# The next image's input load moves from SyncE's DMA queue to ScalarE's

## The diff under test

The four transfers that load the next image are issued by ACT at its place in the written order, with the same two waits, and no longer by SP. The load of image 0 stays with SP. The step `A load` keeps its place in the order.

```diff
+        def load_x(eng, im):
+            x = A["x"][im.i]
+            for k, (a, b) in enumerate(((0, HT + 2), (HT + 2, HR + 2))):
+                u, v = max(a, 1), min(b, HR + 1)
+                eng.dma_start(xpad[0:CH, u:b, 1:W + 1], x[:, u - 1:b - 1, :]).then_inc(x_in[k], 16)
+                eng.dma_start(xpad[CH:P, a:v, 1:W + 1], x[:, HR - 1 + a:HR - 1 + v, :]).then_inc(x_in[k], 16)
...
-            def load_x(im):
...
-            load_x(Image(0, 0, 0))
+            load_x(sp, Image(0, 0, 0))
...
-            def load_next(im):
-                if isinstance(im.i, int) and im.i == IMAGES - 1:
-                    return
-                bank_a.full(sp, im, "conv", CHUNKS - 1)
-                sp.wait_ge(regrouped, RG * im.i + RG)
-                load_x(before(im, -1))
...
-            slots(sp, {"load": load_next, "wi": wi, "e2": e2, "out": store}, first={"prepare": prepare},
+            slots(sp, {"wi": wi, "e2": e2, "out": store}, first={"prepare": prepare},
...
+            def load_next(im):
+                if im.i == IMAGES - 1:
+                    return
+                bank_a.full(act, im, "conv", CHUNKS - 1)
+                act.wait_ge(regrouped, RG * im.i + RG)
+                load_x(act, before(im, -1))
...
-            slots(act, {"conv": conv, "patches": patches, "involve": involve, "zt": zt, "logits": logits,
+            slots(act, {"load": load_next, "conv": conv, "patches": patches, "involve": involve, "zt": zt, "logits": logits,
```

## The program it belongs to

```python
def tok(x):                       # per image
    y = relu(batchnorm(conv1_w @ x + conv1_b))
    wdyn = conv2_w @ y + conv2_b                      # 9 taps per pixel
    return einsum('bckhw,bkhw->bchw', unfold3x3(x), wdyn)
h = tok(x)
h = h + attn(layernorm(h))        # layernorm, q/k softmax, kv, MLP with gelu
f = layernorm(h)
u = relu(f @ Wi.T + bi)
for l in range(2):                # routed expert + shared expert + residual
    u = relu(shared_l(u) + routed_l(u, route_id) + u)
out = h + u @ Wo.T + bo
```

## Where the time went without the edit

| | before |
|---|---|
| median of 3 runs | 801.46 us (795.96 to 801.78) |
| profiled execution | 801.76 us, span 799.9 us |
| busy share | PE 85%, DVE 77%, ACT 67%, POOL 56% |
| chain that ended last | DVE 37%, PE 32%, ACT 11%, POOL 8%, issue 6%, DMA 3%, SP's queue 3% |
| mean granted TensorE clock | 0.931 of full speed |
| an x load, four transfers | 288, 272, 256 and 240 KB |

### Profiler output for the unedited kernel

How to read it: one execution, slowest core, us unless ns; L and a number is a source line. 1 busy time by engine, 2 the same in 40 slices (tenths; PEclk the granted TensorE clock), 3 DMA queues, 4 the chain that set the end, 5 groups by cost and what they waited for, 6 DMA issues and landing times.

```text
span 799.9 us, 16905 instructions
## 1 busy us (share of the span) xinstructions
PE 675.9 (85%) x6201; PEld 469.0 (59%) x6201; DVE 615.6 (77%) x1495; ACT 533.4 (67%) x912; POOL 446.0 (56%) x650
## 2 busy tenths in 40 slices
PE   2869674887499989998999899989999979988887
PEld 0556552666376667764776477657766655464434
DVE  6776887897899859985998689885998788685221
ACT  0224313584669867986788687876798778889853
POOL 0075449638963976198708971697439952732200
PEclk9779777997699999999999999999999999999999
DMA  6242046004000331004300430052000200030132
GB/s 85 63 55 58 1 87 74 1 2 76 0 2 9 59 63 35 2 21 69 73 2 15 75 74 2 8 82 53 21 9 25 57 20 14 22 74 14 38 75 66
DMA packets 60982, 31.68 MB, mean 40 GB/s; under 512 B 42660, under 2 KB 55780, under 8 KB 60900
## 3 DMA queue, kind: packets, MB, share of 16 engines
q1 hardware_dynamic: 59424, 30.59, 20.5%
q10 hardware_dynamic: 1476, 0.01, 0.1%
HBM read 20.09 MB, written 10.50 MB: 38 GB/s over the span
## 4 chain that ended last, share of the span: by engine, by line
DVE 37%; PE 32%; ACT 11%; POOL 8%; issue 6%; DMA 3%; SPq 3%; ACTq 0%; DVEq 0%; POOLq 0%
PE psum L1202 6%; DVE ge_lo L939 5%; DVE bn L824 5%; PE psum L1190 5%; PE psum L1195 4%; ACT normed L597 4%; DVE wide L818 3%; DMA ew<-expert_w 3%; POOL st L491 2%; DVE kmx L840 2%; DVE kmx L873 2%; PE psum L1047 2%; DVE qrow L866 2%; DVE y L801 2%; DVE xrun L814 2%
## 5 line engine op out<-in xcount | busy, mean ns | idle before, releaser
L491 POOL TENSOR_TENSOR st<-st,neg_half 128x16 f32<-128x16 f32 x48 | 143.0, 2979 | 3.8
L481 POOL TENSOR_TENSOR st<-bn 128x16 f32<-128x16 f32 x48 | 19.5, 407 | 194.7 <-DVE bn L824 194.1
L610 ACT ACTIVATE gelu<-psum,b_col 128x512 f32<-128x512 f32 x128 | 87.2, 684 | 39.6 <-PE psum L1163 39.0
L939 DVE TENSOR_TENSOR ge_lo<-gelu,ge_hi 128x1024 f16<-128x1024 f32 x64 | 87.9, 1385 | 5.9 <-ACT ge_hi L615 5.5
L959 DVE TENSOR_TENSOR h<-psum,h 128x512 f32<-128x512 f32 x32 | 22.1, 689 | 88.8 <-PE psum L1202 88.6
L597 ACT ACTIVATE normed<-h,st 128x64 f32<-128x64 f32 x256 | 86.4, 428 | 0.0
L1190 PE MATMUL psum<-hid_a,ew 128*128 128x512 f32 x128 | 71.6, 656 | 11.4 <-DMA ew<-expert_w 10.0
L615 ACT ACTIVATE ge_hi<-gelu 128x1024 f16<-128x1024 f32 x64 | 67.6, 1057 | 5.9
L1195 PE MATMUL psum<-hid_b,ew 128*128 128x512 f32 x128 | 69.2, 637 | 0.7 <-ACT hid_a L619 0.5
L824 DVE BATCH_NORM_STATS2 bn<-h 128x6 f32<-128x64 f32 x512 | 69.3, 209 | 0.0
L1202 PEld LDWEIGHTS psum<-fo_w,hid_c 128*128 128x128 f32 x512 | 61.7, 192 | 0.9
(11 more groups left out here) (208 smaller groups left out, 1879.9 us busy)
## 6 DMA issues: line engine op xcount, KB each, us to landing
ew<-expert_w SPq DMA_DIRECT2D x64, 129.0 KB, 2.1
out<-h SPq DMA_DIRECT2D x64, 128.0 KB, 2.4
xpad<-in_x SPq DMA_DIRECT2D x8, 288.0 KB, 5.8
xpad<-in_x SPq DMA_DIRECT2D x8, 272.0 KB, 4.5
xpad<-in_x SPq DMA_DIRECT2D x8, 256.0 KB, 6.8
expert_w<-sp SPq DMA_DIRECT2D x2, 1024.0 KB, 11.7
xpad<-in_x SPq DMA_DIRECT2D x8, 240.0 KB, 6.8
z3T<-in_constants SPq DMA_DIRECT2D x1, 134.0 KB
```

Source lines behind the costliest of these rows:

```text
L491: link(pool.tensor_tensor(s[:, 7, :], s[:, 6, :], neg_half[:, 0:HT], ALU.pow))
L610: act.activation(gelu[:, u % 2, f, :], psum[:, b, :], ACT.Gelu, bias=b1_col[:, f:f + 1]).then_inc(freed[b], 1)
L939: dve.tensor_tensor(ge_lo[:, u % 3, :, :], gelu[:, u % 2, :, :], ge_hi[:, u % 3, :, :], ALU.subtract).then_inc(ge_low, 1)
```

## Expected

It took the loop of ACT eviction, SP weight fetch and TensorE product to bind the four steady stages. A loss of 4.1 - 2.5 = 1.6 us a stage, 6 to 7 in four, gave 801.5 + 6.5 = 808 us, range 796 to 815.

## On the chip

Faster: a run takes 0.57% less time than it did.

| | before | after |
|---|---|---|
| median | 800.83 us (793.26 to 803.8, 20 runs) | 795.33 us (788.87 to 799.65, 20 runs) |
| ratio | | 0.9943, 95% interval 0.9923 to 0.9963 |
| profiled execution, span | 801.76 us, 799.9 us | 798.27 us, 796.5 us |
| chain: SP's queue, DMA, ACT's queue | 3%, 3%, 0% | 0%, 2%, 2% |
| mean granted TensorE clock | 0.931 | 0.929 |

The change made the kernel faster by 0.57%. The profiled execution of after lies 3 us above its median, so the two traces differ by 3.4 us where the medians differ by 5.5.

A forecast was written before the change was run, and what follows sets the result against it.

The forecast's parts named there:

- ACT's later work slides by the 4.1 us of four issues: Four steady stages: ACT's issues cost what SP's cost, delaying its evictions and the next fetch; loss 1.6 us a stage.
- what the wait costs: TensorE's wait for expert weights, 2.52 us in the stage shown, 9.7 us in four, all the change could remove there.
- the filling slots: Stages that fill the pipeline: ACT has more idle time there, so nothing was added for its issues.
- The loop that binds: Four steady stages: ACT evicts an expert product, freeing an ew slot; SP fetches the next weights into it; TensorE multiplies.
- The way to the other side: If ACT issues all four in well under 1 us, most of the 9.7 us goes, giving about 793 us.
- the class with the largest chance: Whole kernel: a change within 1%, chance 0.5, against 0.1 for faster and 0.4 for slower by over 1%.

## Afterwards

### Why the prediction was wrong

**The main cause.** The kernel became faster because x is now issued before the last three expert-weight fetches of a stage, 5.6 us earlier in the stage shown, and because ACT could issue it without stopping its data path. Before, SP issued x in front of the last two fetches; the fetch for the seventh product then took 4.4 to 5.1 us to land beside x, against 2.0 to 3.0 us after, and in the stage shown went out 0.7 us later; no run separated these two. TensorE waited 9.7 us for weights in the four stages that have both an x load and expert work; after, 0.2 us. From the start of the sixteen LayerNorm activations to the first store the stage went from a mean of 28.07 to 24.18 us. That the earlier issue does it, and not the other queue, is shown by leaving x on SP and issuing it one expert step earlier: 790.96 us against 799.40, and stretches of 24.0 us.

**The step that failed: ACT's later work slides by the 4.1 us of four issues.** The prediction took ACT for one in-order worker, whose evictions come after the issues. The size of the issue time was right (4.49 us in the trace), but ACT's sequencer issued x while its data path still had nine LayerNorm activations and two evictions to run, and the next eviction started only 0.20 us late. Making ACT wait for its own eviction first, with the change otherwise as it was, took that overlap away: ACT idled 4.45 us, the stage took 30.6 us in the mean of four and the kernel 808.66, ratio 1.0108. The predicted 808 was thus close to the time of a kernel whose sequencer does not run ahead, though in part by luck: there a stage lost 2.6 us, where the prediction had 1.6. The Trainium skill, page "Advanced Engine Details and Errata", section Sequencer and Instruction Queues, describes this: the sequencer pushes engine instructions into a queue and goes on reading. The trace agrees with that, with 0.20 against 4.45 us of idle time.

**A term that was too small: what the wait costs.** The prediction priced the loss to weights at 2.5 us a stage, 9.7 in all, and took this for all that the change could remove. The wait also cost clock. Behind it the granted TensorE clock had a mean of 0.64 over the next 4.7 us in the stage shown, and the products from the seventh first-layer one to the end of the involution took 4.62 to 4.66 us in each of the four; without the wait they take 3.06 us at a granted clock of 1.00. 2.3 us less before the seventh product and 1.6 behind it make the 3.9 us a stage.

**A term that was left out: slot 0.** The prediction added nothing for the filling slots, since ACT has more idle time in them. In slots 1 and 2 this held. In slot 0 it did not: with nothing queued on ACT, the four issues stood in front of an eviction that TensorE waited 2.96 us for. With image 1's load alone moved to ACT the kernel took 803.42 us, ratio 1.0055 (1.0018 to 1.0093), and with image 1's load alone back on SP 791.34 us. The traces show 2.2 to 2.4 us of it directly: from the x issue to stage B's first transposes it is 7.00 or 7.01 us in the three kernels in which SP issues this load, and 9.18 to 9.45 us in the three in which ACT does. Beyond that the traces scatter too much to show it: the first LayerNorm activation of slot 3 starts at 265.5, 267.6 and 267.3 us in the former and at 274.2, 271.8 and 266.7 us in the latter.

**Where the rest of the 15.5 us went.** About 1.0 us is given back in each of slots 5 to 7: the DVE subtraction of the MLP's low half took 2.27 us there instead of 1.23. In slot 5 of after it starts while GpSimd's 1.90 us subtraction runs and ends 1.09 us after that one; in before GpSimd's had ended at 391.04 us when the one on DVE began at 391.26. After:

```profile
392.05 1.90 POOL L498 TENSOR_TENSOR zn<-h,st 128x1024 f32<-128x1024 f32 x1
...
392.77 2.27 DVE L939 TENSOR_TENSOR ge_lo<-gelu,ge_hi 128x1024 f16<-128x1024 f32 x1
```

The 2.27 us appear at this point in the traces in which the stage got shorter, and not in that of before. The Trainium skill, page "SBUF — State Buffer", section "SBUF: two separate sides", says that DVE and GpSimd share a port pair that one instruction holds to its end; these rows agree with it, but no run took the overlap away, so this is argued and not shown. Another 6 us of the traces' difference lies before the first expert stage, beyond the 2.4 us of slot 0. Part of it is TensorE's clock: 64 products of slot 1 took 7.04 us at a granted clock of 0.50 in the trace after and 3.92 us at 1.00 in that before. The same 7.04 us also occurs where x stayed on SP and the filling slots are unchanged, and 3.97 us where ACT issues x in slot 0, so this varies between executions. Whether the change makes it likelier stays open.

**What was right.** The loop that binds, eviction to fetch to product, and that x stood in it. The way to the other side that the prediction gave, fetches that no longer stand behind x, with 793 us, is what happened, for another reason than the one given: it asked for issues of well under 1 us in all, and they took 4.49; and it blamed the issuing, where the longer landing beside x cost the fetch more. That 793 lies close to the measured 795.33 us is luck: it knows neither the 15.5 us that the stages gained nor what the rest of the kernel gave back. The same balance left the change within 1%, the class with the largest chance.

### What to carry to other kernels

Price a transfer's issue on a computing engine by what that engine's data path has queued when its sequencer reaches it: beneath eleven queued activations and evictions 4.49 us of issue cost 0.20 us, behind a semaphore wait 4.28 us cost 4.45. Before moving a load to another queue, try moving it in the order of the old one: four issues taken out from in front of two urgent fetches gave 3.9 us a stage on ACT's queue and 4.1 on SP's. Look at the landing time of an urgent fetch too, not only at when it is issued: beside 1 MB of x it was 5.1 us instead of 2.0. When a wait of TensorE goes, look at the granted clock behind it, which here was worth another 1.6 us for a wait of 2.5.

### What the runs showed of the hardware

- Issuing is not short on either engine: in the stage shown the four x transfers of 240 to 288 KB took 4.1 us on SP and 4.5 us on ACT; over slots 0 to 6 of the two traces it was 3.6 to 4.9 us, but for one load on SP of 12.1 us, in slot 1. The Trainium skill, page "DMA: Bandwidth & Descriptors", section "Issuing engines are not separate DMA queues", says that several issuing engines only save the time to initiate a transfer; with the two queues giving the same stage (24.0 and 24.2 us) the runs agree.
- The first weight fetch of 129 KB behind the issue of x took 4.4 to 5.1 us to land in the four stages of before, with x on the same queue, and 4.2 to 4.3 us in those of after, with x on the other. With x on SP and issued one expert step earlier, the fetches behind it took 1.9 to 2.3 us.
- When ACT's sequencer began the first issue, eleven ACT instructions had still to begin on the data path (nine LayerNorm activations and two evictions, at 358.20 us). It was eleven in each of slots 2 to 6 of after, in slot 2 all of them LayerNorm activations. What lies behind this number no run tested.
- TensorE's idle times of 1.96 to 3.02 us behind a late fetch, one in each of the four stages of before, were each followed by a fall of the granted clock (in the stage shown to a mean of 0.64 over the next 4.7 us). One of 1.84 us, in a stage of the kernel with image 1's load alone on ACT, was followed by 1.00.
